# Two-layer graph attention: the mask made earlier in the slot, a second output tile, three normals on ScalarE, and a narrower wait before x_mid is turned

### What is the reference?

```python
def layer(x, adj, Wq, Wk, Wv, Wo, bo, gamma, beta):   # x (32, 256, 256), adj (32, 256, 256) of 0 and 1
    Q = x @ Wq
    K = x @ Wk
    V = x @ Wv
    sc = jnp.einsum('bld,bmd->blm', Q, K) * scale     # 1 / 16
    sc = jnp.where(adj == 0, -jnp.inf, sc)
    ...                                               # rows with no neighbour: 0
    w = jax.nn.softmax(sc, axis=-1)
    out = jnp.einsum('blm,bmd->bld', w, V)
    y = x + out @ Wo + bo
    return layer_norm(y, gamma, beta)
# x = layer(x, adj, L0 weights); x = layer(x, adj, L1 weights)
```

### What does the change do?

Four things. VectorE makes the mask of item k+2 just before it masks the scores of item k, where it did so at the end of the slot. The output of layer 1 goes to two tiles in turn, each with its own store semaphore. The normals of items 4 to 6 are made by ScalarE, as those of the later items, and their x_mid one slot later on GpSimd; the bias addition of items 6 and 7 comes behind the low half of x in its slot, no longer ahead of it. TensorE's wait before it turns x_mid through ps_xt is for the low half of the previous item turned in this way, no longer for that of all items before.

```diff
@@ -44,9 +44,9 @@
 class Item:
 
 
-    def __init__(self, layer, n, b, n2, n8, b4, round, mask, turned, b2, due):
+    def __init__(self, layer, n, b, n2, n8, b4, round, mask, turned, b2, due, out_due):
         self.layer, self.n, self.b = layer, n, b
-        self.turned, self.b2, self.due = turned, b2, due
+        self.turned, self.b2, self.due, self.out_due = turned, b2, due, out_due
         self.n2, self.n8, self.b4, self.round = n2, n8, b4, round
         self.mask = mask
 
@@ -78,7 +78,7 @@
     QUADS, QUAD = 4, 32
     TURNED = range(4, B - 2)
     IN_PLACE = range(7, 58)
-    ON_SCALAR = range(7, ITEMS - 2)
+    ON_SCALAR = range(4, ITEMS - 2)
     UNTURNED = [k for k, (layer, b) in enumerate(ORDER) if layer == 1 and b not in TURNED]
     SCALE = -1.0 / float(D) ** 0.5
     ROOT_D = float(D) ** 0.5
@@ -91,7 +91,8 @@
         return Item(layer, n=turn * BODY + k, b=turn * (BODY // 2) + b, n2=k % 2, n8=k % 8, b4=b % 4,
                     round=turn * 2 + b // 4, mask=b % 8,
                     turned=b in TURNED, b2=(b - TURNED.start) % 2,
-                    due=turn * (BODY // 4 * DMA) + ((b - TURNED.start) // 2 + 1) * DMA)
+                    due=turn * (BODY // 4 * DMA) + ((b - TURNED.start) // 2 + 1) * DMA,
+                    out_due=turn * (BODY // 4 * DMA) + b // 2 * DMA)
 
     def wait_items(eng, sem, it, lag=0):
 
@@ -161,7 +162,7 @@
         adj_in = [sb(f"adj_in{i}", [P, LC, L], I32) for i in range(4)]
         mask = [sb(f"mask{i}", [P, LC, L], BF16) for i in range(8)]
         x_mid = [sb(f"x_mid{i}", [P, LC, D]) for i in range(4)]
-        x_out = sb("x_out", [P, LC, D])
+        x_out = [sb(f"x_out{i}", [P, LC, D]) for i in range(2)]
         blocks = [sb(f"blocks{i}", [P, QUADS, P]) for i in range(2)]
         xt_mid = [sb(f"xt_mid{i}", [P, QUADS, P]) for i in range(2)]
         bounce = [nc.dram_tensor(f"bounce{i}", [QUADS, QUAD, QUADS, P], F32, kind="Internal").ap() for i in range(2)]
@@ -211,7 +212,7 @@
         xt_loaded = [sem(f"xt_loaded{i}") for i in range(4)]
         x_loaded = [sem(f"x_loaded{i}") for i in range(4)]
         adj_loaded = [sem(f"adj_loaded{i}") for i in range(4)]
-        stored = sem("stored")
+        stored = [sem(f"stored{i}") for i in range(2)]
         bounced = [sem(f"bounced{i}") for i in range(2)]
         turned_loaded = [sem(f"turned_loaded{i}") for i in range(2)]
         blocks_done = sem("blocks_done")
@@ -329,7 +330,7 @@
                     sp.dma_start(bounce_in[mid.b2], blocks[mid.b2][:]).then_inc(bounced[mid.b2], DMA)
                 if mid is not None and mid.layer == 1:
                     sp.wait_ge(out_done, mid.b + 1)
-                    sp.dma_start(out_rows[mid.b], x_out[:]).then_inc(stored, DMA)
+                    sp.dma_start(out_rows[mid.b], x_out[mid.b4 % 2][:]).then_inc(stored[mid.b4 % 2], DMA)
                 if mid is not None and mid.layer == 0 and mid.turned:
                     sp.wait_ge(bounced[mid.b2], mid.due)
                     sp.dma_start(xt_mid[mid.b2][:], bounce_out[mid.b2]).then_inc(turned_loaded[mid.b2], DMA)
@@ -337,12 +338,13 @@
             run_slots(sp, slot)
 
             sp.wait_ge(out_done, B - 2)
-            sp.dma_start(out_rows[B - 3], x_out[:]).then_inc(stored, DMA)
+            sp.dma_start(out_rows[B - 3], x_out[(B - 3) % 2][:]).then_inc(stored[(B - 3) % 2], DMA)
             for i, (b, tile) in enumerate(((B - 2, prior_out), (B - 1, last_out))):
                 for c in range(LC):
                     sp.wait_ge(last_done, i * LC + c + 1)
-                    sp.dma_start(out_rows[b][:, c, :], tile[:, c, :]).then_inc(stored, DMA)
-            sp.wait_ge(stored, DMA * (B - 2 + 2 * LC))
+                    sp.dma_start(out_rows[b][:, c, :], tile[:, c, :]).then_inc(stored[b % 2], DMA)
+            for i in range(2):
+                sp.wait_ge(stored[i], DMA * ((B - 2) // 2 + LC))
 
 
         @block.tensor
@@ -482,7 +484,8 @@
 
             def transpose_mid(later, n):
 
-                wait_items(pe, xt_lo_done, later, lag=1)
+                if n != UNTURNED[0]:
+                    wait_items(pe, xt_lo_done, item(UNTURNED[UNTURNED.index(n) - 1], 0))
                 if n == UNTURNED[0]:
                     pe.wait_ge(w_lo_done, A_READY[1])
                 if n == UNTURNED[TURNED.start]:
@@ -779,6 +782,8 @@
                     low_half_of_pt(before)
                 if it.layer == 0 and k > 0 and not (k in PAIRED and k % 2 == 0):
                     make_mask(it)
+                if k % 2 == 0 and k + 2 in PAIRED and ORDER[k + 2][0] == 0:
+                    make_mask(item(k + 2, turn))
                 mask_scores(it, before, 0)
                 for n in next_x(k):
                     if n in UNTURNED:
@@ -797,8 +802,6 @@
                 low_half(it, v_hi_done, v_lo[it.n2][:], ps_sv[it.n2][:, :, 1, :], v_hi[it.n2][:], v_lo_done)
                 if k == PAIRED.start - 2:
                     low_half_of_h(item(PAIRED.start, 0), PAIRED.start)
-                if k % 2 == 0 and k + 2 in PAIRED and ORDER[k + 2][0] == 0:
-                    make_mask(item(k + 2, turn))
                 mid = item(k - 3, turn)
                 if mid is not None and mid.layer == 0 and mid.turned:
                     dve.wait_ge(mid_done, mid.b + 1)
@@ -895,9 +898,9 @@
                     nc.gpsimd.tensor_tensor(x_mid[it.b4][:], normal[it.n2][:], per_row(beta[0]),
                                             ALU.add).then_inc(mid_done, 1)
                 else:
-                    if not isinstance(it.b, int) or it.b > 0:
-                        pool.wait_ge(stored, it.b * DMA)
-                    nc.gpsimd.tensor_tensor(x_out[:], normal[it.n2][:], per_row(beta[1]),
+                    if not isinstance(it.b, int) or it.b > 1:
+                        pool.wait_ge(stored[it.b4 % 2], it.out_due)
+                    nc.gpsimd.tensor_tensor(x_out[it.b4 % 2][:], normal[it.n2][:], per_row(beta[1]),
                                             ALU.add).then_inc(out_done, 1)
 
             def bias_of_x(it, k):
@@ -921,10 +924,9 @@
 
             def slot(k, turn):
                 it, old, mid = (item(k + d, turn) for d in (0, -2, -3))
-                bias_first = k in (POS[1, 0], POS[1, 1], LAST)
                 if k - 3 in ON_SCALAR:
                     add_beta(mid, k - 3, turn)
-                if bias_first:
+                if k == LAST:
                     bias_of_x(it, k)
                 for n in next_x(k):
                     if ORDER[n][0] == 0 and k != PAIRED.start - 3:
@@ -944,7 +946,7 @@
                     add_beta(old, k - 2, turn)
                 if k == 0:
                     scale_gamma(0)
-                if not bias_first:
+                if k < LAST:
                     bias_of_x(it, k)
                 if k == 3:
                     scale_gamma(1)

```

### What does the profiler show before the change?

One profiled execution on the slowest core, in us unless ns is written; L12 is line 12 of the kernel. 1 busy time (PEld: TensorE's weight loads), 2 busy tenths in 40 slices (PEclk: granted clock), 3 DMA queues, 4 the chain that ended last, 5 costly groups with the idle time before them and its releaser, 6 DMA issues.

```text
span 427.3 us, 8533 instructions
## 1 busy us (share of the span) xinstructions
PE 406.4 (95%) x2330; PEld 352.1 (82%) x2330; DVE 356.1 (83%) x1166; ACT 321.8 (75%) x949; POOL 302.6 (71%) x326
## 2 busy tenths in 40 slices
PE   7999869999999999999899999999999999997993
PEld 6998858878888888888788888888888888887983
DVE  2578929988889888988789898889899898886887
ACT  3476715688888778888687888888887988876774
POOL 1548745868695887877587787778688687748554
PEclk9999969999999999999999999999999999999998
DMA  7962210442525245262424426251523512120002
GB/s 258 326 204 94 81 51 1 148 149 74 178 92 173 79 139 159 99 197 75 150 74 149 146 98 196 74 182 63 188 85 113 185 56 93 51 75 25 26 25 98
DMA packets 55399, 50.52 MB, mean 118 GB/s; under 512 B 3136, under 2 KB 52032, under 8 KB 55360
## 3 DMA queue, kind: packets, MB, share of 16 engines
q1 hardware_dynamic: 55360, 50.08, 36.5%
HBM read 34.87 MB, written 15.20 MB: 117 GB/s over the span
## 4 chain that ended last, share of the span: by engine, by line
PE 71%; DVE 11%; POOL 5%; issue 5%; ACT 4%; DMA 3%; DVEq 0%; SPq 0%; POOLq 0%; ACTq 0%
PE ps_sv L479 32%; PE ps_h L421 14%; PE ps_o L370 8%; PE ps_xt L370 6%; PE ps_pt L354 5%; PE ps_h L370 3%; POOL xt_lo L871 2%; ACT prob L634 1%; DMA out_dram<-x_out 1%; DVE blocks L807 1%; DVE ps_sv L740 1%; DVE centred L715 1%; DVE mask L814 1%; DVE ps_xt L752 1%; DMA xt_in<-in_x_t_dram 1%
## 5 line engine op out<-in xcount | busy, mean ns | idle before, releaser
L479 PE MATMUL ps_sv<-hc_hi,xt_lo 128*128 128x512 f32 x252 | 105.5, 419 | 0.0
L479 PE MATMUL ps_sv<-hc_hi,xt_hi 128*128 128x512 f32 x252 | 99.6, 395 | 0.0
L479 PE MATMUL ps_sv<-hc_lo,xt_hi 128*128 128x512 f32 x252 | 99.1, 393 | 0.0
L634 ACT ACTIVATE prob<-ps_sv,neg_max 128x256 f32<-128x256 f32 x128 | 60.9, 476 | 46.2 <-DVE neg_max L740 43.5
L900 POOL TENSOR_TENSOR x_out<-normal,beta 128x512 f32<-128x512 f32 x30 | 38.8, 1295 | 46.7 <-DMA out_dram<-x_out 26.2
L695 DVE TENSOR_TENSOR v_lo<-ps_sv,v_hi 128x512 fp32r<-128x512 f32 x64 | 44.2, 691 | 17.6 <-ACT v_hi L641 17.6
L479 PEld LDWEIGHTS ps_sv<-hc_hi,xt_hi 128*128 128x128 f32 x252 | 47.8, 190 | 11.1
L479 PEld LDWEIGHTS ps_sv<-hc_lo,xt_hi 128*128 128x128 f32 x252 | 48.2, 191 | 8.4
L479 PEld LDWEIGHTS ps_sv<-hc_hi,xt_lo 128*128 128x128 f32 x252 | 48.0, 191 | 8.0
L566 ACT ACTIVATE hc_hi<-ps_h 128x512 fp32r<-128x512 f32 x62 | 37.2, 600 | 22.1 <-PE ps_h L421 13.8
L740 DVE CUSTOM_DVE_ANT_0 ps_sv<-ps_sv,mask 128x256 f32<-128x256 f32 x128 | 52.9, 415 | 0.0
(11 more groups left out here) (138 smaller groups left out, 1159.3 us busy)
## 6 DMA issues: line engine op xcount, KB each, us to landing
xt_in<-in_x_t_dram SPq DMA_DIRECT2D x32, 256.0 KB, 3.1
adj_in<-in_adj_dram SPq DMA_DIRECT2D x32, 256.0 KB, 3.9
x_in<-in_x_dram SPq DMA_DIRECT2D x32, 256.0 KB, 3.8
out_dram<-x_out SPq DMA_DIRECT2D x30, 256.0 KB, 2.2
bounce<-blocks SPq DMA_DIRECT2D x26, 256.0 KB, 2.0
xt_mid<-bounce SPq DMA_DIRECT2D x26, 256.0 KB, 2.8
w_WqT<-in_L_WqT_dram SPq DMA_DIRECT2D x2, 256.0 KB, 4.2
w_WkT<-in_L_WkT_dram SPq DMA_DIRECT2D x2, 256.0 KB, 4.7
```

Source lines behind the costliest of these rows:

```text
L479: last = nc.tensor.matmul(ps_sv[it.n2][:, c, :, :], u[:, f, rows], w[:, f, H_AND_C[it.n2], :], start=(i == 0), stop=(i == len(terms) - 1))
L634: last = nc.scalar.activation(prob[:, c, :], ps_sv[it.n2][:, c, 0, :], ACT.Exp, scale=-1.0, bias=neg_max[it.n2][:, c:c + 1], accum_out=row ...
```

### How long did it take before?

| | before |
|---|---|
| median of 3 runs | 428.16 us (427.76 to 428.36) |
| profiled execution | 429.11 us, span 427.3 us |
| busy TensorE / VectorE / ScalarE / GpSimd | 95% / 83% / 75% / 71% |
| TensorE clock granted, mean | 0.989 |
| GpSimd: x_out, idle before it | 46.7 us, 26.2 of them until a store had landed |

### Did it help?

The kernel now needs 2.2% less time.

| | before | after |
|---|---|---|
| median, runs side by side | 427.96 us (427.58 to 428.36, 4 runs) | 418.53 us (418.39 to 418.60, 4 runs) |
| ratio | | 0.9779, 95% interval 0.9762 to 0.9796 |
| profiled execution | 429.11 us, span 427.3 us | 418.58 us, span 416.8 us |

What follows compares the result with a forecast made beforehand. TensorE, busy 95% of the span, was taken to bound the kernel. About 6.5 us net at the start plus 3.2 us for the second tile, mask and normals zero, gave 428.2 - 9.7 = 418.5 us, range 416.0 to 422.5.

Steps and rivals of the forecast that it cites:

- the start: First slot of layer 1: narrower wait and bias addition behind the low half, net gain of about 6.5 us.
- the rest: Terms beyond the start: second output tile 3.2 us, mask zero, normals of three items on ScalarE about zero.
- The wait before the turn of x_mid and the clock behind it: First slot of layer 1: 5.14 us of wait removed, about 2.0 us on score matmuls, 0.7 us on the turn.
- what comes back: New TensorE waits: about 0.8 us for x's low half in the pair's projection, some 0.5 us one slot later.
- The bias addition behind the low half: At the first slot of layer 1, GpSimd's low half no longer follows a bias addition; no separate size given.
- The normals on ScalarE: Normals of three items made by ScalarE: about zero.
- The second output tile: Removes GpSimd's 26.2 us of store waits; counted 3.2 us, from waits of 2.4 us near the end and 1.5 in the loop.
- The mask: Moves into VectorE time mostly spent waiting for scores; delays exponentials with over 1 us in hand: zero.
- The rival, 432 us,: Moved masks delay probabilities, TensorE waits 0.5 us in 24 slots; normals lengthen the start; near 432 us; chance of slower 0.05.

### Why was the prediction right, and where its terms were off?

The prediction was 418.5 us (416.0 to 422.5) and the time 418.53 us. The direction and the main cause are shown: TensorE no longer stands for 5.14 us before it turns x_mid and no longer makes the scores behind at half clock; this wait alone put back cost 4.6 us of the 9.4. That the sum fits to 0.1 us is luck: the start was put 1.0 us too high, the rest 0.6 us too low, and the base (428.2 us, where the kernel before took 427.8 us beside the last runs) 0.4 us too high.

The medians form a square. With the start's parts alone (narrower wait, order of GpSimd's work, three normals) the kernel took 422.35 us; with the early mask and the second output tile alone 424.04 us; with both 418.53 us; with neither 427.8 us. So by the medians the start's parts give 5.5 us and the other two 3.8 us, whichever is made first, and 5.5 + 3.8 is the whole. The kernel before scattered much more than the others (426.38 to 430.81 us), so against it the two sizes have 95% intervals of 4.0 to 8.3 us and 1.5 to 4.8 us.

- **The wait before the turn of x_mid and the clock behind it, the main cause.** Putting the wide wait alone back cost 4.6 us: TensorE stood for 4.11 us and then made its scores at a granted clock of 0.50. The prediction gave the start 6.5 us net of what would come back; the traces show 5.7 us and the medians 5.5 us. What came out was right (about 7.8 us up to the end of the scores, 5.14 + 2.0 + 0.7 by the prediction). The mis-sized term is what comes back: the prediction counted 0.8 us for TensorE's wait at its next projection (of two items at once) and 0.5 us for VectorE's low half one slot later; they measured 0.97 and 1.08 us. The low half of x on GpSimd held VectorE up too: it waited 0.70 us in the same slot for its turn in the order of low halves.
- **The bias addition behind the low half.** The prediction let it help. With it and the three normals undone together, the kernel took 418.54 us, no difference. TensorE's first wait changed by 1.23 us, but the next one by 0.69 us the other way, so the order is worth about 0.5 us with the narrow wait. With the wide wait the two undone cost about 0.9 us (424.04 against 423.09 us), where TensorE's wait was 5.32 us with the old order and 4.11 us with the new one.
- **The normals on ScalarE: about zero.** By the trace they cost about 0.3 to 0.5 us, where ScalarE's high halves came later and TensorE waited 0.33 us for the low half of the probabilities. That would cancel what the order won; it was argued from the trace and not measured alone.
- **The second output tile: 3.2 us predicted.** This step was right in part. Near the end it was sized at 2.4 us and gave 1.7 us, as a wait of 0.6 us stayed; with one tile alone put back, 1.0 us of it returned. For the loop the prediction took the four waits for low halves, 1.5 us, to stand mostly behind a store. They do, but one slot back and only together with the late mask: in the trace of before all four follow GpSimd's longest waits for stores (2.33 to 3.15 us), while just ahead of three of the low halves GpSimd had waited 1.07 us for squares, which the mask had pushed back. With one output tile alone put back the kernel took 419.33 us, 0.8 us slower, and only 0.2 us of the loop's waits returned.
- **The mask: zero predicted.** This was the wrong term. It is right that the exponentials could bear the delay; no wait for probabilities appears in the loop. But the prediction only asked what the mask would delay in its new place, and not what it had delayed in its old one: the residual of the next slot, and through squares and rstd GpSimd's low half. With the mask late again the kernel took 420.16 us, 1.6 us slower. The mask had lengthened too, up to 1.52 us, where it began beside a GpSimd addition. Both undone together cost 3.8 us, where 3.2 had been predicted, all of it under the tile's name.
- **The rival, 432 us,** asked for 0.5 us of waiting in each of 24 slots for delayed probabilities. No such wait came, and the masks became cheaper on the way: the same 26 took 11.8 us of VectorE's time instead of 17.8.

What stays open: how 3.8 us divide between mask and tile. By medians they cost 1.6 and 0.8 us when undone alone; by the starts of the slots each cost 1.9 us, but the execution traced with one tile had begun 1.2 us early, and no run says why. The narrower wait alone on the kernel before was not run, nor were the order and the normals one by one.

### What carries over to other kernels?

A wait on a counting semaphore that covers more than the data needed can cost twice: once for the wait, and again for the matmuls made at the lower clock behind it; here 5.1 us of wait stood for 7.8 us until the scores were done, of which 5.7 were kept. When an operation is moved, ask what it held up in its old place as well as in its new one: follow its engine's next results to the bottleneck. A total of waits says little: of GpSimd's 26.2 us for stores only the five waits of 2.3 us and more had a wait of TensorE behind them. Look at what released the instruction just ahead of the one that the bottleneck waits for, and then one slot further back. A short delay can be in no list of waits, since the rows of two matmuls overlap (0.39 us long, 0.23 us apart); the starts of the same instruction, slot by slot, show it.

### What did the runs show of the hardware?

A VectorE mask (128x512, int32 to bfloat16) took 0.42 us when GpSimd was idle or at its small operations, and up to 1.52 us when it began beside a GpSimd addition: in the trace of before the mask began at 92.00 us, 0.05 us behind a GpSimd addition of 1.29 us. So it ended 0.28 us behind the addition, and so did the others in that trace that began inside a GpSimd addition (1.45 us at 65.82, 1.36 us at 141.59, 0.64 us at 166.48). It works the other way round too: GpSimd's small addition (var_eps, 128x2), mostly 0.20 us, took 0.45 us where it began 0.02 us behind a mask:

```profile
108.32 0.42 DVE L814 TENSOR_SCALAR mask<-adj_in 128x512 bf16<-128x512 int32 x1
108.34 0.45 POOL L917 TENSOR_TENSOR var_eps<-square_sum,d_eps 128x2 f32<-128x2 f32 x1 [0.40 <-ACT square L592]
```

The Trainium skill, "SBUF — State Buffer", section "SBUF: two separate sides", says that VectorE in a two-port mode and GpSimd share one port pair, that whichever instruction starts first has it to its end, and that the other is blocked until then. The trace agrees in size: 1.24 us of addition left and 0.28 us of mask. Whether this mask runs in such a mode, no run here shows.

Waits of 4.11, 5.14 and 5.32 us of TensorE were followed by a granted clock of 0.50. Waits of 2.20 us (GpSimd's old order with the narrow wait) and 2.36 us (near the end, in the kernel before) left it at 1.00. But one of 1.79 us near the end, in the traced execution with the late mask and one tile, was followed by 0.50 from about 381.5 to 384.6 us, and one of 1.60 us at the same place with one tile alone was not. So the length of a single wait does not tell whether the clock falls.
